# A scan block woven with attention and gated linear attention: scatters moved into the scan, softplus and small multiplications moved between engines

## The edit

- The 16 scatters come behind the softplus in GpSimd's order, and scatter j waits until 2j + 1 units of the scan are done. The last two turns keep them in a row.
- The softplus of tiles 0 and 1 of `dt`, and that of the gate, go from GpSimd to VectorE, in three operations instead of four: ScalarE writes 1 + e. For tiles 2 and 3, ScalarE writes (1 + e) - 1 and GpSimd keeps three operations.
- The multiplication by `g_norm_weight` goes from GpSimd into the eviction of the transposed result on ScalarE.
- The last tap of the convolution is written by ScalarE when it evicts the bank; VectorE has three operations for each tile instead of four.
- The tables of the order are new.

```diff
 ORDER = {
-    "SP": [0, 1, 4, 10, 1, 1, 2, 1, 1, 1, 1, 6, 1],
-    "POOL": [1, 1, 1, 27, 7],
+    "SP": [0, 2, 2, 4, 1, 6, 2, 1, 2, 1, 1, 1, 1, 5, 1],
+    "POOL": [0, 1, 2, 11, 1, 8, 1, 2, 2],
...
-    "DVE": [2, 1, 1, 9, 1, 5, 34, 1, 6, 1, 9, 11, 1, 15, 1, 1, 3, 2, 3, 4, 2, 1, 1, 2, 1, 2, 1, 3, 1, 2, 4, 2,
...
+    "DVE": [3, 9, 1, 1, 4, 1, 6, 1, 8, 1, 4, 2, 5, 1, 5, 1, 13, 1, 4, 14, 1, 16, 2, 3, 2, 2, 2, 5, 2, 1, 1, 1,
...
-        gnorm = sb("gnorm", GV)
+        gnorm = sb("gnorm", 1)
...
-            def late_part(late):
+            def late_part(late, turn=None):
...
                         if j == 0:
                             pool.wait_ge(lv.sem, lv.named(late, "routed"))
                             apart(pool)
+                        if turn is not None:
+                            pool.wait_ge(decay_used.sem, decay_used.at(turn, j * NU // (TOPK * NT) + 1))
+                            apart(pool)
                         g.indirect_dma_start(rows_dram, bass.IndirectOffsetOnAxis(ap=slot_at[:, j:j + 1], axis=0),
                                              stage[:, j % NT], None).then_inc(scattered.sem, 16)
...
                 marked("a_off", offsets(sp_, turn, a_off, a_rs, s))
-                yield from late_part(late)
                 yield
...
-                for c in range(NCT):
-                    yield
-                    pool.wait_ge(sa.sem, sa.named(turn, f"sp_exp{c}"))
+                for c in range(2, NCT):
+                    yield
+                    pool.wait_ge(sa.sem, sa.named(turn, f"sp_log{c}"))
                     apart(pool)
-                    s = sp_.step(g.tensor_scalar(dtu[:, c], sp_exp[c], 1.0, -1.0, ALU.add, ALU.add).then_inc(sp_.sem, 1))
-                    pool.wait_ge(sp_.sem, sp_.at(turn, s))
                     s = sp_.step(g.tensor_tensor(dtu[:, c], sp_exp[c], dtu[:, c], ALU.subtract).then_inc(sp_.sem, 1))
-                    yield
-                    pool.wait_ge(sa.sem, sa.named(turn, f"sp_log{c}"))
                     pool.wait_ge(sp_.sem, sp_.at(turn, s))
                     s = sp_.step(g.tensor_tensor(dtu[:, c], sp_log[c], dtu[:, c], ALU.add).then_inc(sp_.sem, 1))
                     pool.wait_ge(sp_.sem, sp_.at(turn, s))
                     marked(f"dt{c}", sp_.step(g.tensor_tensor(dt[:, c], dt[:, c], dtu[:, c], ALU.add).then_inc(sp_.sem, 1)))
+                yield from late_part(late, turn)
...
-                pool.wait_ge(ra.sem, ra.named(turn, "g_exp"))
-                apart(pool)
-                s = rp.step(g.tensor_scalar(cs, g_abs, 1.0, -1.0, ALU.add, ALU.add).then_inc(rp.sem, 1))
...
-                marked("g_soft", rp.step(g.tensor_tensor(g_log, cs, g_relu, ALU.add).then_inc(rp.sem, 1)))
-                yield
-                pool.wait_ge(B.freed_sem(("gg", 1)), B.freed_at(turn, ("gg", 1)))
-                for t in range(NT):
-                    s = rp.step(g.tensor_tensor(gg[:, t].rearrange("p (h n) -> p h n", h=GH), gg[:, t].rearrange("p (h n) -> p h n", h=GH), gnorm[:, :].unsqueeze(1).broadcast_to([P, GH, GV]), ALU.mult).then_inc(rp.sem, 1))
-                marked("gg", s)
-                yield
...
                 for c in range(NCT):
                     yield
-                    empty(A, turn, ("hid", c), hid[:, c, KCONV - 1:])
+                    act.wait_ge(A.ready.sem, A.filled_at(turn, ("hid", c)))
+                    a.activation(dt[:, c], A.bank(("hid", c)), ACT.Copy, scale=conv_w[:, c, KCONV - 1:KCONV])
+                    a.activation(hid[:, c, KCONV - 1:], A.bank(("hid", c)), ACT.Copy).then_inc(A.freed_sem(("hid", c)), 1)
...
                     act.wait_ge(sa.sem, sa.at(turn, mark[f"sp_exp{c}"]))
+                    s = sa.step(a.activation(dtu[:, c], sp_exp[c], ACT.Identity, bias=1.0).then_inc(sa.sem, 1))
+                    if c >= 2:
+                        act.wait_ge(sa.sem, sa.at(turn, s))
+                        sa.step(a.activation(dtu[:, c], dtu[:, c], ACT.Copy, bias=-1.0).then_inc(sa.sem, 1))
                     marked(f"sp_log{c}", sa.step(a.activation(sp_log[c], sp_exp[c], ACT.Ln, bias=1.0).then_inc(sa.sem, 1)))
+                    if c == 1:
+                        yield
...
+                ra.step(a.activation(cs, g_abs, ACT.Identity, bias=1.0).then_inc(ra.sem, 1))
                 marked("g_log", ra.step(a.activation(g_log, g_abs, ACT.Ln, bias=1.0).then_inc(ra.sem, 1)))
...
-                    empty(B, turn, ("goT", c), goT[:, c])
+                    empty(B, turn, ("goT", c), goT[:, c], scale=gnorm[:, :])
...
-                    s = sv.step(d.tensor_scalar(dt[:, c], hid[:, c, 0:SEQ], conv_w[:, c, 0:1], None, ALU.mult).then_inc(sv.sem, 1))
-                    for k in range(1, KCONV):
-                        dve.wait_ge(sv.sem, sv.at(turn, s))
+                    for k in range(KCONV - 1):
+                        if k:
+                            dve.wait_ge(sv.sem, sv.at(turn, s))
                         s = sv.step(d.scalar_tensor_tensor(dt[:, c], hid[:, c, k:k + SEQ], conv_w[:, c, k:k + 1], dt[:, c], ALU.mult, ALU.add).then_inc(sv.sem, 1))
...
                 def dtu_of(c):
-                    dve.wait_ge(sp_.sem, sp_.named(turn, f"dt{c}"))
+                    if c < 2:
+                        dve.wait_ge(sa.sem, sa.named(turn, f"sp_log{c}"))
+                        s = sv.step(d.scalar_tensor_tensor(dtu[:, c], dtu[:, c], 1.0, sp_exp[c], ALU.subtract, ALU.subtract).then_inc(sv.sem, 1))
+                        dve.wait_ge(sv.sem, sv.at(turn, s))
+                        s = sv.step(d.tensor_tensor(dtu[:, c], sp_log[c], dtu[:, c], ALU.subtract).then_inc(sv.sem, 1))
+                        dve.wait_ge(sv.sem, sv.at(turn, s))
+                        s = marked(f"dt{c}", sv.step(d.tensor_tensor(dt[:, c], dt[:, c], dtu[:, c], ALU.add).then_inc(sv.sem, 1)))
+                        dve.wait_ge(sv.sem, sv.at(turn, s))
+                    else:
+                        dve.wait_ge(sp_.sem, sp_.named(turn, f"dt{c}"))
                     marked(f"dtu{c}", sv.step(d.tensor_tensor(dtu[:, c], dt[:, c], u[:, c], ALU.mult).then_inc(sv.sem, 1)))
...
-                dve.wait_ge(rp.sem, rp.named(turn, "g_soft"))
+                dve.wait_ge(ra.sem, ra.named(turn, "g_log"))
+                s = rv.step(d.scalar_tensor_tensor(cs, cs, 1.0, g_abs, ALU.subtract, ALU.subtract).then_inc(rv.sem, 1))
+                dve.wait_ge(rv.sem, rv.at(turn, s))
+                s = rv.step(d.tensor_tensor(cs, g_log, cs, ALU.subtract).then_inc(rv.sem, 1))
+                dve.wait_ge(rv.sem, rv.at(turn, s))
+                s = rv.step(d.tensor_tensor(g_log, cs, g_relu, ALU.add).then_inc(rv.sem, 1))
+                dve.wait_ge(rv.sem, rv.at(turn, s))
                 s = rv.step(d.tensor_tensor_scan(cs, chunk_starts[:, :], g_log, 0.0, ALU.mult, ALU.add).then_inc(rv.sem, 1))
```

More of the change, by code:

```diff
@@ L55 @@
 ORDER = {
-    "SP": [0, 1, 4, 10, 1, 1, 2, 1, 1, 1, 1, 6, 1],
-    "POOL": [1, 1, 1, 27, 7],
-    "ACT": [2, 2, 4, 1, 1, 1, 1, 7, 1, 1, 1, 7, 1, 3, 1, 1, 2, 2, 2, 1, 1, 9, 9, 1, 7, 1, 3, 1, 1, 1, 4, 1, 4,
-        2, 3, 1, 7, 1, 2, 1, 2, 1, 1, 1, 2, 1, 1, 1, 1, 1, 1, 1, 2, 1, 1, 1, 2, 1, 2, 1, 1, 1, 6, 1, 2, 1, 1, 1,
-        4, 4, 1, 1, 6, 1, 2, 1, 4],
-    "DVE": [2, 1, 1, 9, 1, 5, 34, 1, 6, 1, 9, 11, 1, 15, 1, 1, 3, 2, 3, 4, 2, 1, 1, 2, 1, 2, 1, 3, 1, 2, 4, 2,
[5 rows of a table removed]
+    "SP": [0, 2, 2, 4, 1, 6, 2, 1, 2, 1, 1, 1, 1, 5, 1],
+    "POOL": [0, 1, 2, 11, 1, 8, 1, 2, 2],
+    "ACT": [0, 2, 1, 1, 7, 2, 2, 2, 2, 2, 2, 2, 3, 14, 1, 11, 5, 1, 2, 1, 3, 1, 4, 1, 3, 1, 4, 1, 3, 1, 3, 1, 2,
+        1, 3, 1, 1, 1, 5, 2, 1, 1, 5, 2, 1, 2, 2, 1, 1, 1, 5, 2, 4, 2, 1, 1, 6, 1, 3, 2, 1, 1, 4, 1, 2, 1, 7],
+    "DVE": [3, 9, 1, 1, 4, 1, 6, 1, 8, 1, 4, 2, 5, 1, 5, 1, 13, 1, 4, 14, 1, 16, 2, 3, 2, 2, 2, 5, 2, 1, 1, 1,
[5 rows of a table added]
 }
 LAST = {
[L72 to L75, removed]
+    "POOL": [2, 8, 1, 8, 1, 1, 2],
+    "ACT": [1, 3, 1, 1, 97],
+    "DVE": [1, 1, 1, 2, 1, 3, 1, 2, 119],
+    "PE": [1, 3, 1, 1, 162],
 }
@@ L550, in _ @@
             sp.dma_start(gk2[:, :], g_gk2).then_inc(weights_in, 16)
-            sp.dma_start(gnorm[:, :], g_norm.partition_broadcast(P)).then_inc(weights_in, 16)
+            for h in range(P // GV):
+                sp.dma_start(gnorm[h * GV:(h + 1) * GV, :], g_norm.rearrange("(n o) -> n o", o=1)).then_inc(weights_in, 16)
             sp.dma_start(area(0, SEQ).rearrange("p (c n) -> p c n", c=NF),
@@ L768, in scan_part @@
                 yield
-                for c in range(NCT):
-                    yield
-                    pool.wait_ge(sa.sem, sa.named(turn, f"sp_exp{c}"))
-                    apart(pool)
-                    s = sp_.step(g.tensor_scalar(dtu[:, c], sp_exp[c], 1.0, -1.0, ALU.add, ALU.add).then_inc(sp_.sem, 1))
-                    pool.wait_ge(sp_.sem, sp_.at(turn, s))
-                    s = sp_.step(g.tensor_tensor(dtu[:, c], sp_exp[c], dtu[:, c], ALU.subtract).then_inc(sp_.sem, 1))
+                for c in range(2, NCT):
                     yield
```

(9 more changed lines are left out.)

## The program it belongs to

```python
# 1: selective scan (INTER 512, NSTATE 16, KCONV 4)
hidden, gate = split(x @ in_proj_w)
hs  = silu(causal_depthwise_conv(hidden, conv_w) + conv_b)
dt, B, C = split(hs @ x_proj_w);  B, C, dt = rms(B), rms(C), rms(dt)
dt  = softplus(dt @ dt_proj_w + dt_proj_b)
s_t = exp(dt_t * A) * s_(t-1) + (dt_t * u_t) * B_t          # u = hs
y_t = sum_n(s_t * C_t);  out = ((y + u * D) * silu(gate)) @ out_proj_w
# 2: gate of an MLP, modulated by causal softmax attention (16 heads of 16)
# 3: gated linear attention, 4 heads, chunks of 64
gk  = log_sigmoid(x @ Wgk1 @ Wgk2 + bgk2) / 16              # decay of the state
o   = chunked_gla(q, k, v, gk)
o   = o / rms(o) * g_norm_weight * silu(g);  out = o @ Wo
# 4: mixture of 32 experts, the best 4 of each token
```

## The kernel as it stood

| | |
|---|---|
| time, median of 3 runs | 3405.76 us (3402.11 to 3414.77) |
| the profiled execution: its own time, its span | 3417.29 us, 3415.5 us |
| TensorE: matmuls, weight loads | 2677.8 us (78%), 1355.5 us (40%) |
| VectorE | 2172.5 us (64%) |
| ScalarE | 1341.8 us (39%) |
| GpSimd | 768.7 us (23%) |
| mean granted TensorE clock | 0.843 |

### One profiled run, no edit

The page is one execution under the profiler, slowest core; times in us unless marked ns, Lnnn a source line. Parts: engine busy times, 40 slices in busy tenths (PEclk is TensorE's granted clock), DMA queues, the critical chain, the costliest instruction groups (busy, mean ns, idle before and its releaser), DMA issues. The chain is left out here.

```text
span 3415.5 us, 37378 instructions
## 1 busy us (share of the span) xinstructions
PE 2677.8 (78%) x11114; PEld 1355.5 (40%) x11114; DVE 2172.5 (64%) x2950; ACT 1341.8 (39%) x2116; POOL 768.7 (23%) x725
## 2 busy tenths in 40 slices
PE   4559886889779977897779778887889788739991
PEld 2124343434443434343434343343434433326760
DVE  2984877478747774588548764877477740225656
ACT  3223653265435443454326522652265313213330
POOL 3100311230123012401141112211230110235554
PEclk8678998799877988698869887997789869859995
DMA  2320221023102211131012211221022130045557
GB/s 90 104 82 17 85 96 57 26 82 102 59 33 69 97 56 44 54 110 68 28 53 99 77 46 52 79 87 58 26 81 104 57 107 14 16 140 150 158 152 311
DMA packets 119730, 275.58 MB, mean 81 GB/s; under 512 B 14272, under 2 KB 62800, under 8 KB 119392
## 3 DMA queue, kind: packets, MB, share of 16 engines
q1 hardware_dynamic: 103392, 232.23, 20.3%
q0 software_dynamic: 13824, 38.55, 3.2%
q10 hardware_dynamic: 2304, 2.20, 0.2%
HBM read 220.95 MB, written 51.98 MB: 80 GB/s over the span
## 5 line engine op out<-in xcount | busy, mean ns | idle before, releaser
L1738 PE MATMUL bank<-scan,ident 128*128 128x512 f32 x1024 | 573.6, 691 | 112.9 <-DVE scan L1216 71.5
L1207 DVE TENSOR_TENSOR_SCAN scan<-scan 128x1024 f32<-128x1024 f32 x256 | 602.4, 2353 | 76.5 <-ACT scan L970 70.4
L970 ACT ACTIVATE scan<-scan,resident 128x511 f32<-128x511 f32 x512 | 339.1, 712 | 371.2 <-DVE scan L1207 365.7
L1380 DVE TENSOR_REDUCE rest<-bank 128x2 f32<-128x1024 f32 (+3 forms) x176 | 198.0, 1129 | 261.5 <-PE bank L1797 192.3
L1738 PEld LDWEIGHTS bank<-scan,ident 128*128 128x128 f32 x1024 | 206.3, 216 | 373.6 <-issue 234.7
L1216 DVE TENSOR_TENSOR scan<-scan 128x1024 f32<-128x1024 f32 x256 | 328.7, 1284 | 34.9 <-PE bank L1643 29.5
L1239 DVE TENSOR_TENSOR scan<-scan 128x1024 f32<-128x1024 f32 x256 | 324.4, 1267 | 41.0 <-PE bank L1738 35.7
L1792 PE MATMUL bank<-rest 32*128 32x384 f32 (+3 forms) x1024 | 283.3, 667 | 72.6 <-issue 38.6
L731 POOL TENSOR_SCALAR rs<-mv 128x4 f32<-128x4 f32 x24 | 10.3, 428 | 1247.1 <-DVE off L1151 1247.1
L1643 PE MATMUL bank<-hT,wslot 128*128 128x512 f32 x512 | 248.6, 608 | 9.9 <-DVE rest L1407 7.7
L875 ACT ACTIVATE scan<-bank 128x512 f32<-128x512 f32 x112 | 66.1, 596 | 461.3 <-PE bank L1632 356.8
(11 more groups left out here) (270 smaller groups left out, 4210.6 us busy)
## 6 DMA issues: line engine op xcount, KB each, us to landing
scan<-bc_dram SPq DMA_DIRECT2D x256, 512.0 KB, 3.7
wslot<-wt SPq DMA_DIRECT2D x64, 384.0 KB, 3.5
rest<-rows_dram SPq DMA_DIRECT2D x160, 134.0 KB
scan<-y_dram SPq DMA_DIRECT2D x32, 512.0 KB, 9.9
scan<-wt SPq DMA_DIRECT2D x4, 1536.0 KB
resident<-w SPq DMA_DIRECT2D x1, 4528.5 KB, 13.4
xa<-x SPq DMA_DIRECT2D x8, 512.0 KB, 3.7
x_dram<-xb SPq DMA_DIRECT2D x8, 512.0 KB, 3.4
```

The lines of the kernel that those rows point to most:

```text
L970: i = a.activation(decay[:, unit % 2, n, 1:], dt[:, c, 1:], ACT.Exp, scale=a_neg[:, c, 2 * pair + n:2 * pair + n + 1])
L1207: d.tensor_tensor_scan(flat, decay[:, unit % 2].rearrange("p n t -> p (n t)"), flat, 0.0, ALU.mult, ALU.add).then_inc(decay_used.sem, 1)
L1380: d.tensor_reduce(nmax[:, t, heads, r].rearrange("p i r -> p r i"), banks(("S", u))[:, :, 0:n * width].rearrange("p r (i k) -> p r i k", i=n),
L1738: m = t_.matmul(A.bank(("y", c)), ident[:, :], drive[:, unit % NDRIVE, n], start=(pair == 0 and n == 0), stop=(pair == NPAIR - 1 and n == 1))
```

## Timing with the edit

Run time went down by 7.6%.

The changed kernel takes 3150.56 us (median of 8 runs, 3138.91 to 3157.0) against 3408.77 us before (median of 8): a ratio of 0.924, with a 95% interval of 0.922 to 0.926, 258 us or 7.6% faster. The forecast was faster, 3325 us, in a range of 3245 to 3395 us: the direction held, and the gain was three times what was forecast.

The account below looks back on a forecast made before the run. Two woven chains bound the middle turns: the scan on VectorE and the score stage's TensorE-VectorE ping-pong. Scatters 46, softplus 35, gate 21 and convolution 7 us sum to 109 us, cut to 80: 3325 us, range 3245 to 3395.

Parts of the forecast that it names:

- The scatters: Score stage: spreading the 16 scatters over the scan ends late VectorE maxima, 7.7 us in each of six turns, 46 us.
- The order: Middle turns: the new weave will not let all of the 109 us through, so 80 us was taken.
- Softplus, gate and the convolution's tap: Around the scan and gate: less waiting and stretch of VectorE; softplus 35 us, gate 21 us, convolution's first product 7 us.
- The rival, scatters holding VectorE up inside the scan: Scan: 96 spread scatters each hold VectorE back about 1.3 us, 125 us, giving about 3470 us; chance of slower 0.08.

## Review

### Why the prediction was right in direction and far too small

The kernel became 258 us faster, and 165 us of that come from one thing: the row of 16 scatters no longer runs beside the attention scores. With that move alone the kernel before took 3246.39 us instead of 3411.85 us, and the score stage of a middle turn (TensorE makes the attention scores, VectorE takes their maxima) 33.2 us instead of 59.6 us. Put back into the changed kernel, the row costs 94 us. The remaining 93 of the 258 us came with the new order, the convolution's tap, the norm's weight, softplus and gate; 25 us are lost again when softplus and gate alone go back to GpSimd. The forecast had named the row, the softplus and the gate; it had 109 us as their sum and cut that to 80 us for what the order would take back.

1. **The scatters, forecast at 46 us, measured at 165 us.** The step that failed was to price the two late maxima by the idle time of VectorE before them, 3.09 and 6.55 us, less the 0.95 us of a calm maximum, 7.7 us a turn, and stop there. The stage lost 26.4 us a turn. About 11.3 us are idle time of TensorE in the stage (59.60 less 46.16, against 33.20 less 31.08). The other 15.1 us are TensorE at its lower clock for most of the stage: the same matmuls were busy 46.16 us at a granted clock of 0.63 and 31.08 us at 1.00. The trace before had it in the open. These are two windows of it, the first with the scatters, the second right behind the last one:

```profile
1352.00:1375.00 23.00, 12.72 (x87) 7.52 (x85) 5.78 (x6) 1.27 (x4) 17.61 (x19) 0.70 0.27 96
1375.00:1399.00 24.00, 22.22 (x66) 6.96 (x66) 12.49 (x12) 0.00 (x0) 0.62 (x1) 0.50 0.00 1
```

   In the first, TensorE waits for VectorE's late maxima and is busy 12.72 of 23 us. In the second the scatters are over and TensorE is busy 22.22 of 24 us, but at 0.50, the lower of its two levels, 1.2 GHz. A calm maximum waiting 0.95 us, as the forecast took it, itself waited for matmuls at half clock; with the scatters moved it waits 0.16 us. The Trainium skill says in "TensorE: Matmul & The Clock Gate", Part 1, that the slow clock is the default, and activity releases it. The trace agrees for the fall: up to 1358 us TensorE was busy without a gap at 1.00, a late maximum then left it idle for 1.66 us, and at 1361 us the clock fell to 0.50. For the release it shows no agreement: the 22.22 busy us of the second window did not raise the clock.

2. **The order, forecast as a loss, measured as a gain.** The forecast took 29 us off the sum because the weave would not let all of it through. With everything changed but the old tables of the order, the kernel took 3261.64 us, 111 us more than with the new ones. In the scan, VectorE's wait for ScalarE's decays is 106.0 us with the old tables and 16.5 us with the new (its idle time before the scan's instructions in all 112.1 and 54.3 us); ScalarE loads its function tables 193 times with the old (247.6 us in all) and 130 times with the new (166.8 us). The loads cannot be all of it, since the kernel before made 193 too and waited 70.4 us. The 7.93 us that VectorE idled near the gate were such a wait, for a decay that stood behind the gate's evictions and table loads on ScalarE, and not for GpSimd's part of the gate. Which engine's order brings the 111 us, and how much of them the loads are, was not tried.

3. **Softplus, gate and the convolution's tap, forecast at 63 us: too much.** With softplus and gate back on GpSimd the changed kernel took 3175.66 us, so the two are worth 25 us, against 56 us forecast, and only in the new order: under the old one the whole bundle, tap and weight with it, made the kernel 15 us slower than the scatters' move alone (3261.64 against 3246.39 us). The 4.91 us for which VectorE waited on GpSimd went, but the distance from the scores to the scan stayed 13 us; with softplus and gate back on GpSimd it is 10.4 us. VectorE's three operations for the second tile take 0.72, 1.64 and 1.64 us beside GpSimd's, not at most 1.09 us each, which bounded the sum. The scan is 8.1 us shorter with the two on VectorE (195.7 against 203.8 us). What the tap alone is worth was not tried.

4. **The rival, scatters holding VectorE up inside the scan, did not come about.** Its price, 1.3 us for each scatter, does not come out of the lines it named: 7.7 us over 16 scatters are 0.5 us each. In the scan it is the scatter that gets longer. In the changed kernel a scatter beside the scan runs for 4.41 us, and VectorE's scan beside it keeps its 2.28 us. Timelines of GpSimd and of VectorE at that time:

```profile
1319.13 4.41 POOL L753 DMA_INDIRECT rows_dram<-stage,slot_at  x1 [7.77 <-DVE scan L1212]
```

```profile
1320.49 2.28 DVE L1212 TENSOR_TENSOR_SCAN scan<-scan 128x1024 f32<-128x1024 f32 x1
1322.69 1.19 DVE L1244 TENSOR_TENSOR scan<-scan 128x1024 f32<-128x1024 f32 x1
```

   Even all 16 in a row beside the first units of the scan gave 3152.77 us, the same time as spread. So what the spread scatters gained is their place, not their spacing.

5. **What stays open.** Why a row of scatters makes VectorE's maxima late was not settled, but the trace shows where. VectorE starts a maximum when TensorE's last matmul for that bank updates a semaphore. Of the kernel before:

```profile
1359.69 1.13 PE L1792 MATMUL bank<-rest 32*128 32x256 f32 x8 [1.66 <-DVE rest L1380]
1360.76 0.39 PE L1797 MATMUL bank<-causal,ident_b 128*128 128x256 bf16 x2
1364.01 2.08 PE L1792 MATMUL bank<-rest 32*128 32x256 f32 x8 [2.86 <-issue]
1370.51 1.23 DVE L1380 TENSOR_REDUCE rest<-bank 128x4 f32<-128x1024 f32 x1 [6.55 <-remote]
```

   The maximum at 1370.51 us, the fourth of the stage, belongs to the fourth bank's matmuls, which end at 1361.15 us. Their semaphore's update is recorded at 1370.48 us, 9.3 us later, and VectorE starts 0.03 us behind it, as it does in calm times; TensorE had meanwhile run the next bank's matmuls, from 1364.01 us on. The maxima before and after it start 4.7 and 8.9 us behind the end of their matmuls, and in each of the six turns with the row the latest maximum starts 8.9 to 10.1 us behind. So VectorE was not slow: what came late was the release by TensorE. The other direction was not late, TensorE starting 0.06 us after a maximum ends. With the scatters moved, or with a row of GpSimd multiplications in their place (825 ns each, the stage at 33.2 us), the same maximum starts 0.04 us behind its matmuls. What in the scatters holds the update back stays open, and not every row does: in the changed kernel with the row put back, the five updates that fall beside its first five scatters come 0.01 us after the matmul. "SBUF — State Buffer" of the Trainium skill, section "Who interferes with whom", says that a VectorE instruction with at most one SBUF input, outside its 2-port modes, does not contend with GpSimd, and one with two does with a GpSimd instruction that reads SBUF. The maxima read only a bank, and the row of multiplications, which delays none of them, fits this. In the changed kernel the row, put back, costs 94 us by another road, a single wait of 18.9 us a turn for the norms behind it in GpSimd's order.

### What to carry to other kernels

When TensorE and a second engine play ping-pong, each waiting for the other's last result, price a disturbance by the whole stage and its granted clock, not by the late instructions alone: here the stall cost 11 us a turn and the half clock that followed it 15. Work that nobody waits for (a scatter of finished rows) belongs behind everything in its engine's order that somebody does wait for; here beside the scan it cost no time that shows, spread or in a row. When operations move between engines, try the order of issue anew: softplus and gate, with the tap and the norm's weight, lost 15 us in the old order, and softplus and gate alone gained 25 us in the new.

### What the runs showed of the hardware

- An indirect DMA issued by GpSimd takes 0.96 us of GpSimd beside the score stage and up to 4.41 us beside VectorE's scan, without lengthening VectorE's instructions (2.28 us).
- Beside a row of such DMAs in the kernel before, the semaphore updates with which TensorE releases VectorE came 9.3 us after the recorded end of the matmul at the latest of the turn shown, against 0.01 us without the row and beside a row of GpSimd multiplications of 825 ns. VectorE's own start stayed 0.03 us behind the update.
- TensorE, busy 22.22 of 24 us in the score stage behind the scatters, stayed at half clock over that whole stretch; the same matmuls with no scatters beside the stage ran at full clock (31.08 against 46.16 us busy).
